# Pairwise field products with Strassen: partial sums made in PSUM, two copies for three, a new order of products, biases shared between two engines

## The chip, the cores and the metric

One core of a Trainium2 chip runs the kernel. The metric is device time in microseconds (us), the median of three runs. Engines by their names in the profile: PE (TensorE matmul), PEld (its weight loads), DVE (VectorE), ACT (ScalarE), POOL (GpSimd), SP (SyncE, which issues every DMA here).

## The reference

For each of 120 pairs of fields (i < j of 16), with x of shape [2048, 16, 256]:

```python
row_idx, col_idx = np.triu_indices(16, k=1)
p, q = x[:, row_idx], x[:, col_idx]
out = jnp.einsum('bpe,pef->bpf', p, weight) * q + bias      # weight [120, 256, 256], bias [120, 256]
```

Everything is fp32.

## The kernel before, in words

The batch is split in two blocks of 1024 columns. In a block, a *row* is one first field i with all its seconds j. Field 13 comes first, then 14, 12, 11, ... 0, so there are 30 rows in all, with 1 to 15 pairs each. The field of a row is split into a rounded part and the rest (`x_split`, HI by ACT in `round_row`, LO by DVE in `low_row`), the weights too (HI by ACT in `round_weights`, LO by POOL in `low_weights`), and a product is three fp32r matmuls of 128x512: HI·HI, HI·LO, LO·HI.

A row is worked off in *turns*. A turn has one *plain* pair: four output tiles `plain(turn, m, t)` of six matmuls each (24 matmuls). Rows of five or more pairs also have *Strassen* turns, which do a second pair by Strassen's seven products (Winograd's form, 21 matmuls) beside the plain one, 45 matmuls in all. The Strassen turns stand behind one or two *lead turns* (plain only), in which the row's sums T1 to T4 of x are made and split: DVE `sum_t1_t2`, `sum_t4_t3`, `low_t`, ACT `round_t`. Rows of fewer than five pairs (the first four of a block, 10 turns) are plain only. In all there are 94 Strassen turns and 52 plain-only ones, 20 of these in the short rows. The sums S1 to S4 of a Strassen pair's weights are made by POOL (`sum_weights`), rounded by ACT (`round_a11`, `round_a12`, `round_s4`, `round_s123`) and lowered by POOL (`low_a11`, `low_a12`, `low_s4`, `low_s123`).

PSUM has eight banks. Four (`sums`) hold the plain tiles, two per m. Four (`parts`) hold the Strassen pair: two chain banks that take turns (`R1 + s.n % 2`), in which A11, S2, S3 and A22 are accumulated, C11_BANK and P5_BANK. Between the products ACT copies the state of the chain: `copy_p1` into C11_BANK, `copy_u2` and `copy_u3` into the SBUF tiles `c12` and `c22`. DVE adds the P5 bank to these, and multiplies the four quarters of the Strassen tile by the second field into `c11`, `c21`, `c22`, `c12` (128x512 each); ACT adds their biases (`add_bias`), and SP stores four quarters of 256 KB. DVE multiplies each plain tile (`multiply`, 128x1024) into one of three `staged` buffers, POOL adds its bias, SP stores 512 KB.

Every engine runs its instructions in the order written, so a wait holds up all that stands behind it on that engine. PE's order in a Strassen turn: plain 00, S2, plain 10, S1, S3, plain 01, A12, A22, the next turn's A11 (`first_product`), plain 11, S4. POOL's: `sum_weights` and `low_a11` of the next Strassen pair, `low_a12` and `low_s4` of this one, `low_s123` of the next, `low_weights`, the two plain biases. SP's in a turn: the load of the plain weights two turns ahead, the late stores of the turn before, Strassen weights, field loads, the stores of this turn. The wait of PE on which most turns below is this one:

```python
                pe.wait_ge(a12_lo_ready, s.n + 1)
                product(C11_BANK, A12, x_part(row, 1, 0), False, True, side_done)
```

Of the kernel before, what the change touches and what calls it, by code (L numbers as in the profile page):

```python
# [21 lines left out]
STAGES = 3  # L22
# [16 lines left out]
S1, S2, S3, S4 = 3, 4, 5, 6  # L39
T1, T2, T3, T4 = 0, 1, 2, 3  # L40
R1, C11_BANK, P5_BANK = 0, 2, 3
# [10 lines left out]
class Turn:  # L52
# [9 lines left out]

    def starts(self):

        return self.after.strassen if self.after else None
# [15 lines left out]

def all_turns():
    turns, plain, strassen = [], 0, 0
    for row in range(BLOCKS * ROWS):
        blk, i = row // ROWS, row_field(row)
        seconds = list(range(FIELDS - 1, i, -1))
        leads = len(seconds) - 2 * periods(row)
        k = 0
        while seconds:
            s = None  # L90
            if k >= leads:
# [4 lines left out]
            turn.period = k - leads if s else None  # L96
# [15 lines left out]
PREPARE = 3  # L112
END_OF_ROW = {t.row: t for t in TURNS if t.last}

# [10 lines left out]
def splits_next(turn):  # L125
# [4 lines left out]
    if not periods(turn.row):  # L130
        return turn.last if row % ROWS == 1 else turn.first
    return turn.period == (3 if late_raw(row) else 0)


def finishes_split(turn):

    return splits_next(turn.before) if turn.period else (splits_next(turn) and turn.strassen is None)
# [6 lines left out]
def interaction_kernel(nc, xt, wt, bt, out):  # L144
    with ExitStack() as ctx:
# [17 lines left out]
        c11 = sbuf("c11", [P, BANK], F32)  # L163
        c21 = sbuf("c21", [P, BANK], F32)
        c12 = sbuf("c12", [P, 2, BANK], F32)
        c22 = sbuf("c22", [P, 2, BANK], F32)
# [18 lines left out]
        a11_lo_ready = sem("a11_lo_ready")  # L185
        a12_hi_ready = sem("a12_hi_ready")
        a12_lo_ready = sem("a12_lo_ready")
        s123_hi_ready = sem("s123_hi_ready")
        s123_lo_ready = sem("s123_lo_ready")
        s4_hi_ready = sem("s4_hi_ready")  # L190
        s4_lo_ready = sem("s4_lo_ready")
# [3 lines left out]
        copied = sem("copied")  # L195
        c22_added = sem("c22_added")
        c12_added = sem("c12_added")
        multiplied = sem("multiplied")
        s_multiplied = sem("s_multiplied")
        biased = sem("biased")  # L200
        s_biased = sem("s_biased")
        stored = [sem(f"stored_{s}") for s in range(STAGES)]
        c11_stored = sem("c11_stored")
        c21_stored = sem("c21_stored")
        c12_stored = [sem(f"c12_stored_{b}") for b in range(2)]
        c22_stored = [sem(f"c22_stored_{b}") for b in range(2)]
# [9 lines left out]

        def block_tile(blk, t):
            return slice(COLS * blk + BANK * t, COLS * blk + BANK * (t + 1))
# [14 lines left out]
        def _(sp):  # L233
# [6 lines left out]
            def load_strassen_weights(n):  # L240

                if n >= 2:
                    sp.wait_ge(a12_lo_ready, n - 1)
                    sp.wait_ge(s4_lo_ready, n - 1)
# [19 lines left out]
            def store_plain(u, m):  # L264
                o = CHUNKS * u.n + m
                sp.wait_ge(biased, o + 1)
# [3 lines left out]
            def store_early(u):  # L270
                sp.wait_ge(s_biased, 4 * u.n + 1)
                sp.dma_start(out_cols[:, u.pair, 0, block_tile(u.blk, 0)], c11[:]).then_inc(c11_stored, 16)
                sp.wait_ge(s_biased, 4 * u.n + 2)
                sp.dma_start(out_cols[:, u.pair, 1, block_tile(u.blk, 0)], c21[:]).then_inc(c21_stored, 16)
                sp.wait_ge(s_biased, 4 * u.n + 3)
                sp.dma_start(out_cols[:, u.pair, 1, block_tile(u.blk, 1)], c22[:, u.n % 2]
                             ).then_inc(c22_stored[u.n % 2], 16)

            def store_late(turn):
                store_plain(turn.plain, 1)  # L280
                u = turn.strassen
                if u:
                    sp.wait_ge(s_biased, 4 * u.n + 4)
                    sp.dma_start(out_cols[:, u.pair, 0, block_tile(u.blk, 1)], c12[:, u.n % 2]
                                 ).then_inc(c12_stored[u.n % 2], 16)
# [5 lines left out]
            load_weights(1)  # L291
            load_field(0, FIELDS - 1)
            load_field(0, FIELDS - 2)
            sp.dma_start(biases[:], bt).then_inc(bias_landed, 16)
            load_field(0, FIRST_FACTORS[2])
            for turn in TURNS:
                row, u, s = turn.row, turn.plain, turn.strassen
                if u.n + 2 < len(PLAIN):
                    load_weights(u.n + 2)
                if turn.before:  # L300
                    store_late(turn.before)
# [5 lines left out]

                if turn.first and 1 <= row % ROWS < ROWS - 3:
                    load_field(row // ROWS, row_field(row + 2))
                if turn.k == 1 and row_field(row) == 1:  # L310
                    load_in_turn(row, 0)
                if turn.k == 1 and row_field(row) == 0:
                    load_in_turn(row, 1)
                store_plain(u, 0)
                if s:
                    store_early(s)

                if row == ROWS - 1 and turn.before.row == row:
                    for done in (turn.before.strassen, turn.before.plain):
                        if done and done.j >= FIRST_FACTORS[2]:  # L320
                            load_field(1, done.j)
            store_late(TURNS[-1])
            for o in range(STAGES):
                sp.wait_ge(stored[o], 16 * len(range(o, CHUNKS * len(PLAIN), STAGES)))
            sp.wait_ge(c11_stored, 16 * len(STRASSEN))
            sp.wait_ge(c21_stored, 16 * len(STRASSEN))
            for b in range(2):
# [417 lines left out]
```

## Time and profile before

| | us |
|---|---|
| median of 3 runs (lowest, highest) | 1390.46 (1389.9, 1392.36) |
| the profiled execution, its own time | 1387.27 |
| its span, first to last instruction | 1385.5 |
| mean granted TensorE clock | 0.994 of full speed |
| HBM read, written | 98.69 MB, 251.66 MB (253 GB/s over the span) |

The span is what the views of the trace cover, 1.8 us less than that execution's time; the execution was 3.2 us below the median of the runs.

### The profile page before, as it was taken

How to read it: one execution, taken by the hardware profiler on the slowest of the kernel's cores; microseconds unless marked ns; L12 is line 12 of the kernel's file. 1: busy time of each engine (PE TensorE's matmuls, PEld its weight loads, DVE VectorE, ACT ScalarE, POOL GpSimd, SP SyncE). 2: the span in 40 equal slices, each digit the busy share in tenths (PEclk: the TensorE clock that was granted, in tenths of full speed). 3: DMA queues.
4: the chain of work that ended last, by engine and by line, in shares of the span. 5: the costliest groups of instructions: out<-in, count | busy, mean ns of one | idle time of the engine just before them, and what ended most of it. 6: DMA issues, size and time to landing. Idle time of an engine off the chain costs nothing.

```text
span 1385.5 us, 17696 instructions
## 1 busy us (share of the span) xinstructions
PE 1286.4 (93%) x5498; PEld 1029.4 (74%) x5498; DVE 1023.5 (74%) x1093; ACT 693.0 (50%) x1329; POOL 1072.5 (77%) x1194
## 2 busy tenths in 40 slices
PE   8798899999999999999989889999999999999998
PEld 6677677777777787877767667777777787878786
DVE  4577878777777877686675878787786778677776
ACT  2244545545545554654631445455455455546554
POOL 4677878878878887887866778788778788878875
PEclk9999999999999999999999999999999999999999
DMA  7767777767776677768877677776786766776676
GB/s 269 262 227 247 253 256 243 263 242 252 256 277 231 227 251 248 283 246 325 290 262 247 214 245 258 250 261 233 258 275 248 251 239 229 261 258 251 241 282 236
DMA packets 140509, 351.54 MB, mean 254 GB/s; under 512 B 15104, under 2 KB 15232, under 8 KB 140416
## 3 DMA queue, kind: packets, MB, share of 16 engines
q1 hardware_dynamic: 140416, 350.41, 71.8%
q8 instruction: 45, 0.74, 0.2%
q14 instruction: 48, 0.39, 0.1%
HBM read 98.69 MB, written 251.66 MB: 253 GB/s over the span
## 4 chain that ended last, share of the span: by engine, by line
POOL 40%; PE 34%; DVE 10%; issue 10%; DMA 3%; ACT 2%; SPq 0%; DVEq 0%; POOLq 0%; ACTq 0%
PE sums L343 21%; PE parts L352 14%; POOL staged L600 13%; POOL w_plain L556 5%; POOL s_raw L563 4%; POOL s_raw L565 4%; DVE staged L665 4%; POOL w_strassen L581 3%; POOL w_strassen L576 3%; POOL w_strassen L592 3%; POOL s_raw L568 3%; POOL ws_raw L571 2%; DMA w_raw<-wt 1%; DMA ws_raw<-wt 1%; DVE t_raw L654 1%
## 5 line engine op out<-in xcount | busy, mean ns | idle before, releaser
L343 PE MATMUL sums<-x_split,w_plain 128*128 128x512 f32 x3504 | 873.7, 392 | 47.4 <-DVE staged L665 38.1
L343 PEld LDWEIGHTS sums<-x_split,w_plain 128*128 128x128 f32 x3504 | 658.0, 189 | 201.7 <-DVE staged L665 38.5
L600 POOL TENSOR_SCALAR staged<-staged,biases 128x1024 f32<-128x1024 f32 x292 | 390.8, 1339 | 235.5 <-DVE staged L665 231.8
L665 DVE TENSOR_TENSOR staged<-sums,fields 128x1024 f32<-128x1024 f32 x292 | 356.0, 1221 | 122.0 <-PE sums L343 82.0
L352 PE MATMUL parts<-t_split,w_strassen 128*128 128x512 f32 x1128 | 302.8, 390 | 0.6 <-ACT c L484 0.6
L495 ACT ACTIVATE c<-c,biases 128x512 f32<-128x512 f32 x376 | 254.5, 722 | 91.1 <-DVE c L717 49.6
L352 PE MATMUL parts<-x_split,w_strassen 128*128 128x512 f32 x846 | 245.3, 398 | 43.0 <-POOL w_strassen L581 41.2
L352 PEld LDWEIGHTS parts<-t_split,w_strassen 128*128 128x128 f32 x1128 | 211.6, 188 | 46.5 <-ACT c L484 1.0
L556 POOL TENSOR_TENSOR w_plain<-w_raw,w_plain 128x512 fp32r<-128x512 f32 x146 | 193.0, 1322 | 49.9 <-ACT w_plain L422 49.9
L352 PEld LDWEIGHTS parts<-x_split,w_strassen 128*128 128x128 f32 x846 | 154.0, 188 | 97.8 <-POOL w_strassen L581 68.7
L689 DVE TENSOR_TENSOR c<-parts,c 128x512 f32<-128x512 f32 x94 | 64.8, 689 | 153.7 <-ACT c L490 153.7
L478 ACT COPY parts<-parts 128x512 f32<-128x512 f32 x94 | 53.6, 570 | 195.8 <-PE parts L352 192.9
L422 ACT CAST w_plain<-w_raw 128x512 fp32r<-128x512 f32 x146 | 90.2, 618 | 87.7 <-PE sums L343 75.1
L484 ACT COPY c<-parts 128x512 f32<-128x512 f32 x94 | 55.1, 586 | 150.3 <-PE parts L352 143.8
L630 DVE TENSOR_TENSOR x_split<-fields,x_split 128x1024 fp32r<-128x1024 f32 x60 | 90.3, 1516 | 38.4 <-ACT x_split L460 38.4
L717 DVE TENSOR_TENSOR c<-c,fields 128x512 f32<-128x512 f32 x94 | 106.2, 1130 | 3.2
L592 POOL TENSOR_TENSOR w_strassen<-s_raw,w_strassen 128x384 fp32r<-128x384 f32 x94 | 95.4, 1015 | 5.6 <-ACT w_strassen L445 5.2
L563 POOL TENSOR_TENSOR s_raw<-ws_raw 128x128 f32<-128x128 f32 x94 | 89.4, 951 | 4.7 <-DMA ws_raw<-wt 4.7
L472 ACT CAST t_split<-t_raw 128x512 fp32r<-128x512 f32 x88 | 52.3, 619 | 80.7 <-DVE t_raw L657 70.3
L490 ACT COPY c<-parts 128x512 f32<-128x512 f32 x94 | 55.2, 587 | 70.2 <-PE parts L352 70.2
L636 DVE TENSOR_TENSOR t_split<-t_raw,t_split 128x512 fp32r<-128x512 f32 x88 | 78.2, 909 | 12.4 <-ACT t_split L472 12.4
L706 DVE TENSOR_TENSOR c<-c,fields 128x512 f32<-128x512 f32 x94 | 85.8, 913 | 0.0
(26 smaller groups left out, 837.8 us busy)
## 6 DMA issues: line engine op xcount, KB each, us to landing
out<-staged SPq DMA_DIRECT2D x292, 512.0 KB, 4.3
out<-c SPq DMA_DIRECT2D x376, 256.0 KB, 3.6
w_raw<-wt SPq DMA_DIRECT2D x146, 256.0 KB, 4.0
fields<-xt SPq DMA_DIRECT2D x33, 1024.0 KB, 8.6
ws_raw<-wt SPq DMA_DIRECT2D x94, 256.0 KB, 2.8
fields<-xt SPq DMA_DIRECT2D x2, 512.0 KB, 5.9
biases<-bt SPq DMA_DIRECT2D x1, 120.0 KB, 11.4
```

What stands on the lines that cost most here:

```text
L343: mm = pe.matmul(sums[:, m, tile(t)], w_plain[:, u.n % 2, w, PLAIN_BLOCK[m][c]], x_split[:, turn.row % 2, x, c, tile(t)], start=(c == 0 an ...
L352: mm = pe.matmul(parts[:, bank], w_strassen[:, w, weights], samples(x), start=(opens and w == HI and x == HI), stop=(closes and w == LO), ...
L422: nc.scalar.copy(w_plain[:, n % 2, HI], w_raw[:, n % 2]).then_inc(w_hi_ready, 1)
L495: nc.scalar.activation(tile_of, tile_of, ACTF.Identity, bias=biases[:, column:column + 1]).then_inc(s_biased, 1)
L556: nc.gpsimd.tensor_tensor(w_plain[:, n % 2, LO], w_raw[:, n % 2], w_plain[:, n % 2, HI].bitcast(F32), ALU.subtract).then_inc(w_lo_ready, 1)
L563: nc.gpsimd.tensor_tensor(s_raw[:, 0], ws_raw[:, n % 2, A21], ws_raw[:, n % 2, A22], ALU.add).then_inc(s_summed, 1)
L592: nc.gpsimd.tensor_tensor(w_strassen[:, LO, S1:S3 + 1], s_raw[:], w_strassen[:, HI, S1:S3 + 1].bitcast(F32), ALU.subtract).then_inc(s123_l ...
L600: nc.gpsimd.tensor_scalar(staged[:, o % STAGES], staged[:, o % STAGES], 1.0, biases[:, column:column + 1], ALU.mult, ALU.add).then_inc(bia ...
L630: nc.vector.tensor_tensor(x_split[:, row % 2, LO, :, tile(t)], fields[:, slot_of(i), :, tile(t)], x_split[:, row % 2, HI, :, tile(t)].bitc ...
L665: nc.vector.tensor_tensor(staged[:, o % STAGES], sums[:, m], fields[:, slot_of(u.j), m], ALU.mult).then_inc(multiplied, 1)
L706: nc.vector.tensor_tensor(c22[:, s.n % 2], c22[:, s.n % 2], second(s, 1, 1), ALU.mult).then_inc(s_multiplied, 1)
L717: nc.vector.tensor_tensor(c12[:, s.n % 2], c12[:, s.n % 2], second(s, 0, 1), ALU.mult).then_inc(s_multiplied, 1)
```

## The change

- **Sums in PSUM.** Of the chain's states only P1 is still copied within PSUM (`copy_p1`). The product S1 (P5) is now made early into the bank that becomes C12, and ACT copies it to SBUF (`copy_p5`). DVE makes chain + p5 in PSUM twice: into C12_BANK (S4 is then accumulated on it by PE), and into the other chain bank for C22. So two copies stand for three, and all four final multiplications read PSUM.
- **New order on PE** in a Strassen turn: A11, S1, plain 00, S2, plain 10, A12, S3, plain 01, S4, A22, plain 11. A11 is no longer made in the turn before. A22 follows S4.
- **Weights.** `round_a12` and `low_a12` take A12, A22 and S4 in one instruction each and are done one turn ahead.
- **Tiles and biases.** A Strassen pair is written as two tiles of 1024 columns into `staged`, now six buffers for all tiles (two from a plain-only turn, four from a Strassen one). ACT adds the biases of plain m=0 and of both Strassen tiles (the latter in the next turn), POOL that of plain m=1. SP issues two stores of 512 KB for a Strassen pair instead of four of 256 KB, behind the store of plain m=1 of the same turn, in the next turn.
- **Plain rows use all banks.** In rows without Strassen every other turn puts its tiles into `parts` (`borrows`).
- **Order of loads and row splits.** The first short row's seconds are reversed and field 14 is loaded before 15; field loads come first in SP's turn; the four fields loaded again for block 1 follow turns 2, 3, 5 and 6 of the last row of block 0 (`RELOADED`); in that row field 1 is loaded in turn 4, not 1. In the first three rows of a block the next row is rounded in the last turn. The two halves of `low_row` stand in two turns.

The core of the diff:

```diff
-STAGES = 3
+STAGES = 6
-PREPARE = 3
+PREPARE = 7
+RELOADED = {2: START, 3: START + 1, 5: START + 2, 6: START - 1}
+def rounds_next(turn):
...
     if not periods(turn.row):
-        return turn.last if row % ROWS == 1 else turn.first
+        return turn.last if row % ROWS <= 3 else turn.first
+def borrows(turn):
+    return not periods(turn.row) and turn.plain.n % 2 == 1
...
@@ SP, each turn
+                if turn.first and 1 <= row % ROWS < ROWS - 3:
+                    load_field(row // ROWS, row_field(row + 2))
                 if u.n + 2 < len(PLAIN):
                     load_weights(u.n + 2)
-                if turn.before:
-                    store_late(turn.before)
...
+                if turn.before:
+                    store_late(turn.before)
+                store_plain(turn, 0)
+                if row == ROWS - 1 and turn.k in RELOADED:
+                    load_field(1, RELOADED[turn.k])
@@ PE, plain
                 if t == 0 and u.n > 0:
-                    pe.wait_ge(multiplied, CHUNKS * (u.n - 1) + m + 1)
+                    before = turn.before if borrows(turn.before) == borrows(turn) else turn.before.before
+                    if before:
+                        pe.wait_ge(multiplied, CHUNKS * before.plain.n + m + 1)
@@ PE, Strassen turn
+                pe.wait_ge(a11_lo_ready, s.n + 1)
+                if s.n > 0:
+                    pe.wait_ge(s_multiplied, 4 * (s.n - 1) + 2)
+                product(chain, A11, x_part(row, 0, 0), True, False, chain_done)
+                pe.wait_ge(s123_lo_ready, s.n + 1)
+                if s.n > 0:
+                    pe.wait_ge(s_multiplied, 4 * (s.n - 1) + 3)
+                product(C12_BANK, S1, t_part(T1), True, False, side_done)
+                plain(turn, 0, 0)
+                pe.wait_ge(copied, 2 * s.n + 1)
                 product(chain, S2, t_part(T2), False, False, chain_done)
                 plain(turn, 1, 0)
                 pe.wait_ge(a12_lo_ready, s.n + 1)
                 product(C11_BANK, A12, x_part(row, 1, 0), False, True, side_done)
+                pe.wait_ge(c12_added, s.n + 1)
+                product(chain, S3, t_part(T3), False, False, chain_done)
+                plain(turn, 0, 1)
+                product(C12_BANK, S4, x_part(row, 1, 1), False, True, side_done)
+                pe.wait_ge(c22_added, s.n + 1)
                 product(chain, A22, t_part(T4), False, True, chain_done)
                 plain(turn, 1, 1)
@@ ACT, Strassen turn
+                copy_p1(s)
+                copy_p5(s)
+                if turn.period > 0:
+                    add_strassen_biases(turn.before)
                 if s.n + 1 < len(STRASSEN):
                     round_a11(s.n + 1)
...
+                    round_a12(s.n + 1)
+                add_bias(turn)
@@ DVE, Strassen turn
+                    nc.vector.tensor_tensor(parts[:, C12_BANK], parts[:, chain], p5[:], ALU.add
+                                            ).then_inc(c12_added, 1)
+                    free_tile(turn.tile)
+                    nc.vector.tensor_tensor(staged[:, top, tile(0)], parts[:, C11_BANK], second(s, 0, 0), ALU.mult
+                                            ).then_inc(s_multiplied, 1)
+                    nc.vector.tensor_tensor(parts[:, other], parts[:, chain], p5[:], ALU.add).then_inc(c22_added, 1)
+                    nc.vector.tensor_tensor(staged[:, bottom, tile(1)], parts[:, other], second(s, 1, 1), ALU.mult
+                                            ).then_inc(s_multiplied, 1)
+                multiply(turn, 0)
+                    nc.vector.tensor_tensor(staged[:, top, tile(1)], parts[:, C12_BANK], second(s, 0, 1), ALU.mult
+                                            ).then_inc(s_multiplied, 1)
+                    nc.vector.tensor_tensor(staged[:, bottom, tile(0)], parts[:, chain], second(s, 1, 0), ALU.mult
+                                            ).then_inc(s_multiplied, 1)
+                multiply(turn, 1)
-    nc = bacc.Bacc("TRN2", target_bir_lowering=False, num_devices=1, dynamic_dma_scratch_size=1024)
+    nc = bacc.Bacc("TRN2", target_bir_lowering=False, num_devices=1, dynamic_dma_scratch_size=256)
```

## Rows read from the trace of the kernel before

**Rows 1.** Stretches with each engine's busy time: short rows, longer rows, by block.

```profile
core 0: us, PE busy (x) PEld busy (x) DVE busy (x) ACT busy (x) POOL busy (x), PEclk, DMA share, GB/s
8.90:79.35 70.45, 58.75 (x241) 46.74 (x240) 38.49 (x32) 16.62 (x24) 40.77 (x34) 0.95 0.74 263
79.35:696.40 617.05, 581.46 (x2498) 464.96 (x2499) 470.47 (x513) 328.25 (x641) 498.89 (x566) 1.00 0.73 257
696.40:764.25 67.85, 58.46 (x242) 46.46 (x241) 41.62 (x35) 17.34 (x24) 38.81 (x30) 0.95 0.73 256
764.25:1378.60 614.35, 580.07 (x2499) 465.41 (x2499) 468.38 (x512) 325.71 (x636) 491.44 (x559) 1.00 0.71 249
```

**Rows 2.** Timeline of the weight loads, row of field 6: start, us, what.

```profile
927.24 1.23 PEld L343 LDWEIGHTS sums<-x_split,w_plain 128*128 128x128 f32 x6 [1.30 <-DVE staged L665]
...
933.23 0.53 PEld L352 LDWEIGHTS parts<-x_split,w_strassen 128*128 128x128 f32 x3 [2.03 <-POOL w_strassen L581]
...
947.90 1.32 PEld L343 LDWEIGHTS sums<-x_split,w_plain 128*128 128x128 f32 x6
...
958.10 1.32 PEld L343 LDWEIGHTS sums<-x_split,w_plain 128*128 128x128 f32 x6
```

**Rows 3.** Stretches: a later Strassen turn, and that row's first one.

```profile
947.90:958.10 10.20, 10.20 (x47) 8.45 (x46) 7.01 (x9) 5.86 (x13) 8.34 (x12) 1.00 0.74 257
924.20:937.50 13.30, 10.81 (x47) 8.27 (x46) 10.22 (x12) 7.61 (x15) 10.60 (x12) 1.00 0.78 258
```

**Rows 4.** Waits over the whole span: who for whom, us, times, longest.

```profile
PEld parts L352 <- POOL w_strassen L581: 68.7, 61, 2.0
PEld sums L343 <- DVE staged L665: 38.5, 30, 2.3
```

**Rows 5.** Stretches around the longest gap of block 1's short rows.

```profile
720.00:724.00 4.00, 0.67 (x3) 0.21 (x2) 1.62 (x2) 2.51 (x3) 0.00 (x0) 1.00 1.03 417
724.00:728.00 4.00, 1.98 (x5) 1.63 (x6) 3.00 (x3) 0.10 (x1) 2.02 (x2) 0.54 0.49 197
```

**Rows 6.** Timeline of the same gap: start, us, what, idle before.

```profile
719.83 0.84 PE L343 MATMUL sums<-x_split,w_plain 128*128 128x512 f32 x3
721.30 1.99 ACT L460 CAST x_split<-fields 128x1024 fp32r<-128x1024 f32 x2 [5.54 <-DMA fields<-xt]
726.02 1.19 PE L343 MATMUL sums<-x_split,w_plain 128*128 128x512 f32 x2 [5.35 <-DVE staged L665]
```

**Rows 7.** Groups by line and shape: busy us, mean ns of one, idle before.

```profile
L600 POOL TENSOR_SCALAR staged<-staged,biases 128x1024 f32<-128x1024 f32 x292 | 390.8, 1339 | 235.5 <-DVE staged L665 231.8 <-DMA biases<-bt 3.7
L665 DVE TENSOR_TENSOR staged<-sums,fields 128x1024 f32<-128x1024 f32 x292 | 356.0, 1221 | 122.0 <-PE sums L343 82.0 <-DMA out<-staged 26.4 <-DMA fields<-xt 1.8
L495 ACT ACTIVATE c<-c,biases 128x512 f32<-128x512 f32 x376 | 254.5, 722 | 91.1 <-DVE c L717 49.6 <-DVE c L698 41.0 <-DVE c L706 0.4
L630 DVE TENSOR_TENSOR x_split<-fields,x_split 128x1024 fp32r<-128x1024 f32 x60 | 90.3, 1516 | 38.4 <-ACT x_split L460 38.4
L636 DVE TENSOR_TENSOR t_split<-t_raw,t_split 128x512 fp32r<-128x512 f32 x88 | 78.2, 909 | 12.4 <-ACT t_split L472 12.4
L689 DVE TENSOR_TENSOR c<-parts,c 128x512 f32<-128x512 f32 x94 | 64.8, 689 | 153.7 <-ACT c L490 153.7
L460 ACT CAST x_split<-fields 128x1024 fp32r<-128x1024 f32 x60 | 62.2, 1049 | 12.7 <-DMA fields<-xt 12.7
L478 ACT COPY parts<-parts 128x512 f32<-128x512 f32 x94 | 53.6, 570 | 195.8 <-PE parts L352 192.9 <-DVE c L703 2.8
L472 ACT CAST t_split<-t_raw 128x512 fp32r<-128x512 f32 x88 | 52.3, 619 | 80.7 <-DVE t_raw L657 70.3 <-DVE t_raw L648 10.4
L654 DVE TENSOR_TENSOR t_raw<-fields,t_raw 128x512 f32<-128x512 f32 x22 | 33.1, 1506 | 0.8
L657 DVE TENSOR_TENSOR t_raw<-fields 128x512 f32<-128x512 f32 x22 | 16.0, 729 | 0.8
```

**Rows 8.** DMA issues of the page: KB each, median us to landing.

```profile
out<-staged SPq DMA_DIRECT2D x292, 512.0 KB, 4.3
```

More of the change, by code:

```diff
@@ L61, in __init__ @@
         self.period = None
-    def starts(self):
-        return self.after.strassen if self.after else None
+        self.tile = 0
 FIRST_FACTORS = [FIELDS - 3, FIELDS - 2] + list(range(FIELDS - 4, -1, -1))
@@ L79, in periods, with leads @@
     return (pairs - 1) // 2 if pairs >= SHORTEST else 0
+def leads(row):
+    return FIELDS - 1 - row_field(row) - 2 * periods(row)
 def all_turns():
-    turns, plain, strassen = [], 0, 0
+    turns, plain, strassen, tile = [], 0, 0, 0
     for row in range(BLOCKS * ROWS):
@@ L95, in all_turns @@
             plain += 1
-            turn.period = k - leads if s else None
+            turn.period = k - leads(row) if s else None
+            turn.tile = tile
+            tile += 4 if s else 2
             if turns:
@@ L373, in _ @@
             for turn in TURNS:
-                row, s = turn.row, turn.strassen
-                coming = turn.starts()
+                row, u, s = turn.row, turn.plain, turn.strassen
                 if s is None:
@@ L675, in _ @@
                 u, s = turn.plain, turn.strassen
+                for t in range(TILES):
+                    if lowers_next(turn, t) and s:
+                        low_row(turn.row + 1, t)
                 if next_has_t(turn):
[L677 to L678 removed]
                     sum_t1_t2(turn.row + 1)
[L680 to L683 removed]
@@ L684, in _ @@
-                if next_has_t(turn):
-                    low_t(turn.row + 1, T2)
-                if s:
-                    dve.wait_ge(copied, 3 * s.n + 3)
-                    dve.wait_ge(side_done, 3 * s.n + 1)
-                    nc.vector.tensor_tensor(c22[:, s.n % 2], parts[:, P5_BANK], c22[:, s.n % 2], ALU.add
-                                            ).then_inc(c22_added, 1)
+                if turn.first and periods(turn.row):
+                    low_t(turn.row, T1)
+                    low_t(turn.row, T2)
@@ L691, in _ @@
                 wait_second(dve, u)
-                multiply(u, 0)
+                multiply(turn, 0)
+                for t in range(TILES):
+                    if lowers_next(turn, t) and s is None:
+                        low_row(turn.row + 1, t)
                 if s:
-                    wait_second(dve, s)
-                    if s.n > 0:
-                        dve.wait_ge(c11_stored, 16 * s.n)
-                    dve.wait_ge(side_done, 3 * s.n + 2)
-                    nc.vector.tensor_tensor(c11[:], parts[:, C11_BANK], second(s, 0, 0), ALU.mult
+                    dve.wait_ge(side_done, 3 * s.n + 3)
+                    nc.vector.tensor_tensor(staged[:, top, tile(1)], parts[:, C12_BANK], second(s, 0, 1), ALU.mult
```

301 lines of the change are left out of this document (119 added, 182 removed).

## The prediction

> **What bounds the kernel now.** Read first the stretches [rows 1]. PE is busy for 94% of the longer rows and 83 to 86% of the short ones, so PE sets the time, and the question is which gaps it has. A later Strassen turn without a wait gives its pitch: 45 matmuls in 10.20 us, from one weight load to the same load a turn later [rows 2, 3], 0.2267 us each. So a plain-only turn is worth 5.44, and all 146 x 24 + 94 x 21 = 5478 matmuls 1241.6. A block's short rows (10 turns) should take 54.4 and take 70.45 and 67.85; its longer rows (16 plain-only and 47 Strassen turns) 566.4, and take 617.05 and 614.35 [rows 1]. PE thus loses 16.0 + 13.4 + 50.6 + 47.9 = 128; the first matmul's 8.9 ahead of that and the 6.9 from the last weight load (1378.6) to the end of the span make up the 1385.5.
>
> Next, who causes it. In the longer rows the turns are not alike: a row's first Strassen turn takes 13.30 where a later one takes 10.20 [rows 3]. In the first one PE stands at plain 10 for DVE's multiplication (1.30) and at A12 for POOL's `low_a12` (2.03) [rows 2]; these two, summed over the span, are the first and second of all waits of the weight loads [rows 4]. POOL is busy 8.34 of 10.20 in a later turn and 10.60 of 13.30 in the first [rows 3]: it drags a backlog out of every lead turn. In the short rows the largest gap is another one: ACT, in its fixed order, waits 5.54 for a field to land before it rounds the next row, DVE and PE stand behind it, and PE idles 5.35 [rows 6]. The granted clock in the 4 us after it is 0.54 of full speed, the mean of the 2.4 GHz level and the 1.2 GHz one [rows 5], so the turn behind it is also run slowly.
>
> **The change, part by part.**
>
> *Engines.* Matmuls stay the same in number. POOL loses a plain bias of 1.34 per turn [rows 7]: 8.34 becomes 7.0. ACT loses one copy of nearly 0.6 (0.57 within PSUM [rows 7]) and four biases of 0.72; it gains three of 1024 columns. Their price isn't in the trace: twice 0.72 above, 0.72 below; the two casts of 512 and 1024 columns differ by 1.049 - 0.619 = 0.43 [rows 7], so I take 1.15. ACT: 5.86 - 0.57 - 2.89 + 3.45 = 5.9 (6.7 with twice 0.72). DVE's two adds now write PSUM, which no DVE instruction before does. Below: 0.69, as the add with one PSUM input takes [rows 7]; above, double that; ACT's PSUM-to-PSUM copy at 0.57 is the nearest row and costs no more than its other copies, so 0.69. DVE stays at 7.0 or less. No engine but PE comes near 10.20.
>
> *A later Strassen turn.* Set A11's start at 0; three matmuls take 0.68, six 1.36, and a result is there about 0.16 after its slot (three matmuls run 0.84 [rows 6]). PE: A11 to 0.68, S1 1.36, plain 00 2.72, S2 3.40, plain 10 4.76, A12 5.44, S3 6.12, plain 01 7.48, S4 8.16, A22 8.84, plain 11 10.20. ACT copies P1 0.9 to 1.5 and P5 1.6 to 2.2; S2 needs the first by 2.7. DVE adds C12 once S2 is there, 3.7 to 4.4; S3 needs it by 5.4. It multiplies C11 at 5.7, adds C22 6.4 to 7.1 (A22 needs it by 8.1), multiplies C22 to 7.8, plain m=0 to 9.0, C12 to 9.7, C21 to 10.4, plain m=1 10.5 to 11.7. The next turn needs m=0 at 11.6, C12 (for S1) at 10.9 and m=1 at 13.6. Every wait has about 1 us to spare, also with an add of 1.38. DVE is free from 11.7 to 13.9, and a `low_row` of 1.52 [rows 7] stands there. The weights' parts are a turn ahead, so the POOL wait at A12 is gone. I take 10.20 and 0.05 for chance; below 10.20 it can't go.
>
> *The loop over stores* bounds that from above. A plain m=0 tile takes the buffer of the Strassen top tile of the turn before. That tile's store stands in SP's queue behind the store of plain m=1, which waits for POOL's bias, which waits for DVE's m=1, which comes after m=0, C12 and C21. Around: 1.22 + 0.69 + 0.69 + 1.22 + 1.34 [rows 7] + 4.3 to landing [rows 8] = 9.46, with some five handovers and the first issue 10.0 (estimate). That is 0.2 short of a turn, and the wait has the 1 us above in hand. With POOL's bias slowed and the store behind weight loads it could be 10.8: 0.6 a turn over 72 later turns is 43.
>
> *A row's lead turns.* With one lead turn starting at 0: DVE ends the last m=1 at 1.5, lowers T1 and T2 (2 x 0.91) to 3.3, multiplies m=0 to 4.5, sums T4 and T3 (1.51 + 0.73) to 6.75 [rows 7]; ACT then rounds T3 and T4 (2 x 0.62) to 8.0, and only behind them copies P1, to 8.6. S2 would start at 5.44 + 2.72 = 8.16. Loss 0.5, between 0 and 1.5 as the sums go; plain 10 behind it finds m=1 done at 8.0. Ten such rows: 5. With two lead turns the copy is not behind the sums: 0.3 each for late stores, ten rows, 3. The first longer row of a block also splits itself late: in the turn before, DVE does two sums (1.8), m=0 and two `low_row` (3.0), so plain 00 starts 2 late, and then the copy behind T3 and T4 1.5: 3.5, twice 7. So 128 - 29 = 99 of the longer rows becomes 15.
>
> *Field loads.* 1 MB at 417 GB/s [rows 5] is 2.5 of the queue. A Strassen turn already moves 2.6 MB (four tiles, two weights), 6.3 at that rate. In block 0's last row five more MB come in turns 3 to 7, ahead of the stores that the loop waits for: 12.5 less some 4.5 of slack, 8; in block 1's last row one, 1.5.
>
> *Short rows.* With two sets of banks PE need not wait for the turn before, and the rounding stands behind the field's landing. Left is each row's change: `low_row` for the next row begins after m=0 at 4.2 and ends at 5.7, where PE wants it at 5.2; the second half costs as much. 0.7 each, three times: 2.1, with a wait for the last Strassen multiplications 3 in block 1. In block 0 the first weights and fields land through one queue and the next row can begin at 21.7 at best, 1.4 late; I take 4 (2 to 10). If no gap is long, nor is the clock lowered.
>
> *Ends.* The first matmul stays at 8.9. At the end, DVE's m=1 (1.22), POOL's bias and three stores of 512 KB come after the last matmul: 0.2 + 1.2 + 1.3 + 4.3 and two more stores of half a us or more, 8.1 for 6.9. The smaller DMA scratch space is used by none of SP's transfers: 0.
>
> **The sum.** 1241.6 + 8.9 + 8.1 + losses (4 + 3 + 7 + 5 + 3 + 9.5 + 72 x 0.05 = 35) = 1293.6 as span, 1295.4 as that execution's time (1.8 more), and 1298 as a median, since the profiled execution was 3.2 below the median: 6.6% less.
>
> **Rivals.**
> 1. *The store loop sets the turn*, at 10.5 to 11.2. For it: the loop is but 0.2 shorter than the turn, and a store's landing depends on what the queue holds. Against: the transfers here take 74% of the queue in such a turn [rows 3], and the loop has slack before PE waits. 72 x 0.6 = 43 more: 1338.
> 2. *The first Strassen turns keep their stall*, since the copy of P1 is behind `round_t`, or DVE's sums run long: at 2.5 for each of 22 rows, 55, less the 12 (5 + 7) counted: 1341.
> 3. *Slower.* The store loop at 11.5 or more: from (1390 - 1298) / 72 = 1.3 a turn above 10.20 the gain is gone. It would take landings of some 5.8 in place of 4.3 in every turn. Such a delay the rows show only where fields are loaded too: fields take 2.5 more.
> 4. *The banks' rotation itself costs clock.* In the short rows PE would go through all eight banks with small stops between. With the clock at its 1.2 GHz level in all of these 20 turns PE needs 109 more: 1407; in half of them 1352. Against: the longer rows use all eight banks in each turn, with stops of 1 to 2 us, at a granted clock of 1.00 [rows 1, 2], and 0.95 stands only where a gap of over 5 us was [rows 5, 6]. The Trainium skill (TensorE: Matmul & The Clock Gate, section on psum-queue depth-cycling) tells of a kernel in which cycling through banks made PE stop briefly and the clock swing; by that rule this part would cost, and the trace speaks against it.
> 5. *Nothing happens*, because the queue is the true bound: 350 MB at 417 GB/s are 840 us, so no.
>
> **Chances.** The forecast (1277 to 1320) 0.62; rival 1 0.17; rival 2 0.10; rivals 3 and 4 as slower 0.05; rival 4 in part 0.01; under 1277, with the reload and lead turns free, 0.05. Down to 1277 and up to 1335 the range leaves out about 0.05 below and 0.13 above. About 0.2% is what a measurement of this kernel can tell from no change. Faster 0.94, same 0.01, slower 0.05.
>
> **What would show it.** Right: in the stretches 94 us less idle PE in the longer rows; the waits on `low_a12` gone; later Strassen turns at 10.20; POOL's busy time in a later turn near 7.0; granted clock 1.00 in the short rows; 1.15 for ACT's bias and 0.69 for DVE's adds. Wrong: DVE's m=0 waiting for DMA in most turns (rival 1), PE waiting at S2 for the copy of P1 by over 1 us (rival 2), a clock below 1.00 without a long gap (rival 4).

## The result, and the profile after

The changed kernel takes 1336.68 us, median of four runs (1335.1 to 1340.33), against 1390.29: a ratio of 0.9615, 95% interval 0.9593 to 0.9637, so 3.9% faster. The forecast was 1298 and its range ended at 1335. The profiled execution took 1335.1 us, its span is 1333.3. Against the forecast's span of 1293.6 that is 39.7 more.

The stretches of the changed kernel, with the columns and the order of [rows 1], then the last row of block 0 (field 0), one later Strassen turn, and three short stretches inside that last row:

```profile
core 0: us, PE busy (x) PEld busy (x) DVE busy (x) ACT busy (x) POOL busy (x), PEclk, DMA share, GB/s
8.90:68.75 59.85, 56.00 (x241) 44.50 (x240) 36.86 (x30) 26.95 (x33) 28.36 (x26) 1.00 0.87 306
68.75:676.60 607.85, 583.29 (x2500) 471.26 (x2499) 426.92 (x517) 352.60 (x519) 392.40 (x455) 0.98 0.73 260
676.60:734.70 58.10, 57.22 (x241) 45.93 (x242) 35.47 (x30) 27.93 (x32) 24.72 (x20) 0.97 0.85 299
734.70:1324.80 590.10, 575.93 (x2500) 467.27 (x2498) 424.48 (x514) 349.91 (x513) 385.33 (x447) 1.00 0.72 259
...
575.60:676.60 101.00, 85.46 (x340) 68.68 (x338) 53.15 (x68) 47.51 (x71) 52.43 (x66) 0.90 0.70 247
890.30:900.50 10.20, 10.20 (x46) 8.45 (x46) 7.13 (x9) 5.91 (x10) 7.42 (x10) 1.00 0.73 260
605.15:614.17 9.02, 7.42 (x33) 5.82 (x31) 2.69 (x4) 2.34 (x5) 4.86 (x7) 1.00 0.96 333
614.20:616.60 2.40, 0.46 (x1) 0.49 (x2) 2.40 (x4) 1.17 (x2) 0.00 (x0) 0.68 0.04 17
616.60:620.80 4.20, 4.20 (x11) 3.23 (x11) 1.12 (x1) 3.47 (x6) 2.90 (x6) 0.50 0.75 203
```

By the prediction's own ideals (54.4 for a block's short rows, 566.4 for its longer ones) PE now loses 5.5, 41.5, 3.7 and 23.7, together 74 of the 128 before. The steady turn is as forecast: 10.20, PE busy in all of it, POOL 7.42 for 8.34 [rows 3]. What is left sits in few places. The last row of block 0 is worth 5.44 + 7 x 10.20 = 76.84 and takes 101.00: 24.2 of the 41.5. The weight loads show how (start, us, what, idle before; first the same load one steady turn apart, 891.48 to 901.68, then that last row):

```profile
891.48 1.32 PEld L341 LDWEIGHTS sums<-x_split,w_plain 128*128 128x128 f32 x6
...
901.68 0.41 PEld L341 LDWEIGHTS sums<-x_split,w_plain 128*128 128x128 f32 x2
...
616.11 0.93 PEld L351 LDWEIGHTS parts<-t_split,w_strassen 128*128 128x128 f32 x3 [3.96 <-issue]
...
633.42 0.93 PEld L351 LDWEIGHTS parts<-t_split,w_strassen 128*128 128x128 f32 x3 [4.54 <-issue]
...
661.34 0.93 PEld L351 LDWEIGHTS parts<-t_split,w_strassen 128*128 128x128 f32 x3 [5.06 <-issue]
...
676.65 3.39 PEld L341 LDWEIGHTS parts<-x_split,w_plain 128*128 128x128 f32 x9 [3.62 <-issue]
```

The first three are S1, the second product of a Strassen turn; it waits for the third of the four final multiplications of the turn before, and so for all that DVE does ahead of it. The four waits make 17.2 of the 24.2. The other 7.0 fits the clock, 0.90 over this row and 0.50 behind the first gap: PE is busy 85.46 with 340 matmuls that make 77.1 at the pitch. DVE's multiplications of plain m=0 in three turns of this row, and SP's issues around them (same columns):

```profile
599.81 1.22 DVE L647 TENSOR_TENSOR staged<-sums,fields 128x1024 f32<-128x1024 f32 x1 [0.65 <-DMA out<-staged]
...
614.17 1.23 DVE L647 TENSOR_TENSOR staged<-sums,fields 128x1024 f32<-128x1024 f32 x1 [4.81 <-DMA out<-staged]
...
631.48 1.23 DVE L647 TENSOR_TENSOR staged<-sums,fields 128x1024 f32<-128x1024 f32 x1 [5.39 <-DMA out<-staged]
```

```profile
594.55 1.48 SPq L285 DMA_DIRECT2D out<-staged  x2
602.24 0.33 SPq L275 DMA_DIRECT2D out<-staged  x1
602.62 0.43 SPq L263 DMA_DIRECT2D fields<-xt  x1
603.10 0.84 SPq L247 DMA_DIRECT2D w_raw<-wt  x1
603.98 0.48 SPq L253 DMA_DIRECT2D ws_raw<-wt  x1
604.61 0.50 SPq L275 DMA_DIRECT2D out<-staged  x1
605.15 1.03 SPq L285 DMA_DIRECT2D out<-staged  x2
616.61 0.33 SPq L275 DMA_DIRECT2D out<-staged  x1
616.98 0.43 SPq L263 DMA_DIRECT2D fields<-xt  x1
...
618.87 1.02 SPq L269 DMA_DIRECT2D fields<-xt  x1
...
620.81 1.22 SPq L285 DMA_DIRECT2D out<-staged  x2
```

A field load of 1 MB (L263) stands ahead of the Strassen stores (L285). DVE's m=0 at 614.17 wants the buffer of the first of them, which SP issued at 605.15: 9.0 us later, where the median store lands after 4.5 (4.3 before [rows 8]). One turn earlier, with no field ahead, it was 5.3 (594.55 to 599.81), so this load costs the store 3.7. One turn later two fields stand ahead (L263 and L269), and it is 10.7 (620.81 to 631.48). While DVE waits, the DMA engines are full: their share is 0.96 from 605.15 to 614.17, at 333 GB/s. Then they stand empty, 0.04 over 2.4 us: SP's next store, at 616.61, needs the m=0 that DVE has only just made, and its bias. Next time a field is first in line again.

The waits over the whole span (who for whom, us, times, longest):

```profile
DVE staged L647 <- DMA out<-staged: 110.0, 75, 5.9
...
PEld parts L351 <- issue: 33.3, 31, 5.1
...
PE parts L351 <- DVE staged L693: 20.6, 10, 4.7
```

Of the two that led before [rows 4] POOL's at A12 is gone and DVE's at plain 10 with it; DVE's wait for stores at a plain tile went from 26.4 [rows 7] to 110.0. Of these 75 waits 67 are at m=0 of the 72 later Strassen turns, 0.94 us in the median, and 8 in lead turns, 27.0 in all. So the loop over the six buffers takes up most of PE's spare time of about 1 us in nearly every later turn; 54 of the 72 still take no more than 10.35. And the groups whose prices were open (busy us, mean ns):

```profile
L485 ACT ACTIVATE staged<-staged,biases 128x1024 f32<-128x1024 f32 x188 | 206.0, 1146 | 0.0
L672 DVE TENSOR_TENSOR parts<-parts,p 128x512 f32<-128x512 f32 x94 | 65.4, 696 | 90.1 <-PE parts L351 89.9
L578 POOL TENSOR_SCALAR staged<-staged,biases 128x1024 f32<-128x1024 f32 x146 | 246.7, 1690 | 319.5 <-DVE staged L647 319.5
```

ACT's bias of 1024 columns is 1.15 and DVE's add into PSUM 0.70, both as taken. POOL's bias of m=1 is 1.69, not the 1.34 that I took for the loop over stores [rows 7].

### The profile page after: what moved, and what is told of

Read it like the earlier page. It is cut to its first block, busy times and chain, and to the rows that moved or that the text cites. A ratio compares the mean times of both kernels' runs of the same rounds, so it can differ in the third digit from the quotient of the medians.

```text
span 1333.3 us, 16763 instructions
## 1 busy us (share of the span) xinstructions
PE 1280.0 (96%) x5498; PEld 1034.9 (78%) x5498; DVE 926.7 (70%) x1093; ACT 763.5 (57%) x1099; POOL 833.4 (63%) x954
## 4 chain that ended last, share of the span: by engine, by line
PE 57%; DMA 17%; DVE 10%; POOL 6%; issue 6%; ACT 2%; SPq 1%; POOLq 0%; DVEq 0%; ACTq 0%
PE sums L341 31%; PE parts L351 23%; DMA out<-staged 14%; DVE staged L647 6%; POOL staged L578 4%; PE parts L341 3%; DMA w_raw<-wt 2%; ACT staged L485 2%; DVE t_raw L630 1%; POOL w_strassen L564 1%; DVE t_split L612 1%; DVE staged L693 1%; SPq L275 1%; POOL w_plain L539 1%; DVE staged L696 1%
## 5 line engine op out<-in xcount | busy, mean ns | idle before, releaser
L341 PE MATMUL sums<-x_split,w_plain 128*128 128x512 f32 x3264 | 813.5, 392 | 12.0 <-DVE staged L647 9.3
L341 PEld LDWEIGHTS sums<-x_split,w_plain 128*128 128x128 f32 x3264 | 614.1, 189 | 151.6 <-issue 18.2
L578 POOL TENSOR_SCALAR staged<-staged,biases 128x1024 f32<-128x1024 f32 x146 | 246.7, 1690 | 319.5 <-DVE staged L647 319.5
L477 ACT ACTIVATE staged<-staged,biases 128x1024 f32<-128x1024 f32 x146 | 168.2, 1152 | 117.2 <-DVE staged L647 111.9
L485 ACT ACTIVATE staged<-staged,biases 128x1024 f32<-128x1024 f32 x188 | 206.0, 1146 | 0.0
L564 POOL TENSOR_TENSOR w_strassen<-ws_raw,w_strassen 128x384 fp32r<-128x384 f32 x94 | 95.8, 1020 | 125.9 <-ACT w_strassen L433 125.8
L433 ACT CAST w_strassen<-ws_raw 128x384 fp32r<-128x384 f32 x94 | 48.4, 515 | 200.1 <-PE parts L351 200.1
L677 DVE TENSOR_TENSOR staged<-parts,fields 128x512 f32<-128x512 f32 x94 | 64.9, 691 | 120.1 <-PE parts L351 106.4
L426 ACT CAST w_strassen<-s_raw 128x384 fp32r<-128x384 f32 x94 | 48.4, 515 | 152.1 <-PE parts L351 135.0
L672 DVE TENSOR_TENSOR parts<-parts,p 128x512 f32<-128x512 f32 x94 | 65.4, 696 | 90.1 <-PE parts L351 89.9
L570 POOL TENSOR_TENSOR w_strassen<-s_raw,w_strassen 128x384 fp32r<-128x384 f32 x94 | 95.6, 1017 | 19.3 <-ACT w_strassen L426 18.4
L684 DVE TENSOR_TENSOR staged<-parts,fields 128x512 f32<-128x512 f32 x94 | 65.0, 692 | 10.6 <-DVE parts L681 0.9
L681 DVE TENSOR_TENSOR parts<-parts,p 128x512 f32<-128x512 f32 x94 | 64.9, 691 | 2.5 <-PE parts L351 2.5
L341 PE MATMUL parts<-x_split,w_plain 128*128 128x512 f32 x240 | 58.5, 400 | 6.6 <-POOL w_plain L539 3.3
```

Of the source, the lines that this page charges most:

```text
L341: mm = pe.matmul(sums[:, m, tile(t)] if own else parts[:, TILES * m + t], w_plain[:, u.n % 2, w, PLAIN_BLOCK[m][c]], x_split[:, turn.row % ...
L477: nc.scalar.activation(staged[:, o % STAGES], staged[:, o % STAGES], ACTF.Identity, bias=biases[:, CHUNKS * u.pair:CHUNKS * u.pair + 1]).t ...
L485: nc.scalar.activation(staged[:, o % STAGES], staged[:, o % STAGES], ACTF.Identity, bias=biases[:, column:column + 1]).then_inc(s_biased, 1)
L564: nc.gpsimd.tensor_tensor(w_strassen[:, LO, A12:S4 + 1], ws_raw[:, n % 2, A12:A21 + 1], w_strassen[:, HI, A12:S4 + 1].bitcast(F32), ALU.su ...
L570: nc.gpsimd.tensor_tensor(w_strassen[:, LO, S1:S3 + 1], s_raw[:], w_strassen[:, HI, S1:S3 + 1].bitcast(F32), ALU.subtract).then_inc(s123_l ...
L578: nc.gpsimd.tensor_scalar(staged[:, o % STAGES], staged[:, o % STAGES], 1.0, biases[:, column:column + 1], ALU.mult, ALU.add).then_inc(bia ...
```

## The experiments

The theory after the result: a field load ahead of the turn's stores makes them late, the loop over the six buffers turns that into a wait of DVE, and PE pays it at S1 and plain 00. The rivals: the bytes themselves are what costs; the loop binds in every turn; the banks or the order of the splits cost. Each ratio is to the kernel before on the same chip, with its 95% interval. A "loss" is what a stretch of a run's profiled execution takes over 0.2267 a matmul.

**Field loads behind the stores.** SP issues late stores, field loads, then the store of plain m=0. The same bytes move.

```diff
-                if turn.first and 1 <= row % ROWS < ROWS - 3:
-                    load_field(row // ROWS, row_field(row + 2))
...
+                if turn.before:
+                    store_late(turn.before)
+                if turn.first and 1 <= row % ROWS < ROWS - 3:
+                    load_field(row // ROWS, row_field(row + 2))
...
-                if turn.before:
-                    store_late(turn.before)
-                store_plain(turn, 0)
-
                 if row == ROWS - 1 and turn.k in RELOADED:
                     load_field(1, RELOADED[turn.k])
+                store_plain(turn, 0)
```

> All field loads are issued behind the three late stores of a turn and ahead of the plain m=0 store, one per turn in the last row of block 0 (turns 2 to 6); bytes and waits stay the same. Theory A: the store that the next m=0 waits for no longer has a field ahead of it; the last rows lose some 25 of their 32 over the ideal, the rows with two lead turns some 1.3 each of eight, so 1298 to 1308. Theory B: the bytes are the same, 1330 to 1340. Theory C: the steady loop binds, 1322 to 1335.

Measured 1293.26 us (0.9320, 0.9291 to 0.9350): 43 less than the change, and 5 below what theory A gave it. The last row of block 0 loses 6.3 for 24.2, that of block 1 2.0 for 7.4, the rows of fields 9 to 1 6.8 and 5.5 for 16.7 and 15.7. SP's issues in this kernel and DVE's m=0 behind them, in two turns of that last row:

```profile
597.50 1.41 SPq L285 DMA_DIRECT2D out<-staged  x2
598.96 1.45 SPq L263 DMA_DIRECT2D fields<-xt  x1
...
607.57 0.43 SPq L247 DMA_DIRECT2D w_raw<-wt  x1
608.05 0.79 SPq L253 DMA_DIRECT2D ws_raw<-wt  x1
609.58 0.34 SPq L275 DMA_DIRECT2D out<-staged  x1
609.97 1.51 SPq L285 DMA_DIRECT2D out<-staged  x2
611.52 1.26 SPq L269 DMA_DIRECT2D fields<-xt  x1
```

```profile
604.76 1.23 DVE L646 TENSOR_TENSOR staged<-sums,fields 128x1024 f32<-128x1024 f32 x1 [3.21 <-DMA out<-staged]
...
615.16 1.23 DVE L646 TENSOR_TENSOR staged<-sums,fields 128x1024 f32<-128x1024 f32 x1 [1.17 <-DMA out<-staged]
```

From the stores' issue to DVE's use of the first one's buffer it is 7.3 and 5.2, where 9.0 and 10.7 were seen in the change. As the bytes are the same, it is their order that costs. DVE still waits for a store at m=0 in 70 of the 72 later turns (0.82 in the median): the loop itself has not become shorter.

**Smaller reloads.** The four fields loaded again for block 1 move 64 of 1024 columns; the rest is left out.

```diff
-                sp.dma_start(fields[:, slot_of(f)], x_cols[:, f, :, block_cols(blk)]
+                cols = 64 if blk == 1 and f >= FIRST_FACTORS[2] else COLS
+                sp.dma_start(fields[:, slot_of(f), :, 0:cols], x_cols[:, f, :, COLS * blk:COLS * blk + cols]
```

> The four fields that are loaded again for block 1 move 64 of their 1024 columns (the rest is left out, so block 1 multiplies by old columns). Theory A (a field load stands ahead of the stores in the one DMA queue, and the next plain m=0 waits for one of these stores): the last row of block 0 loses what turns 4, 5, 7 and the next row's first turn wait for those four loads, some 20 of its 24 over the ideal, so 1336.7 becomes 1313 to 1319. Theory B (the transfer rate is the bound there): 3.9 MB less at 264 to 417 GB/s, 9 to 15, so 1322 to 1328. Theory C (the loop over six buffers is too long by itself): these turns still wait at S1, 1328 to 1337.

Measured 1321.66 (0.9512, 0.9473 to 0.9551). The last row of block 0 loses 8.2 for 24.2, the rows of fields 9 to 1 as much as in the change or more (18.4 in a block). So these four loads are 16 of that row's 24.2. As the time lies between theory A's and theory B's, this run alone doesn't tell bytes from order; the one above does.

**Field loads on ACT's queue.** ACT issues all of them, at the head of its turn.

```diff
+                if turn.first and 1 <= row % ROWS < ROWS - 3:
+                    load_field(row // ROWS, row_field(row + 2))
...
+                if row == ROWS - 1 and turn.k - 1 in RELOADED:
+                    load_field(1, RELOADED[turn.k - 1])
```

> All field loads but the first ones go out on ACT's DMA queue at the start of its turn, and not on SP's. Theory A: the stores have no field ahead of them in their queue, but share the transfer engines with it, so part of the gain of the run with the fields behind the stores: 1302 to 1320. Theory B: nothing, 1330 to 1340. Theory C: 1322 to 1335.

Measured 1318.47 (0.9484, 0.9462 to 0.9506): 18 of the 43 us, with DVE still 87.5 us in wait for stores. The loads left SP's queue, not the stores' way. The Trainium skill (DMA: Bandwidth & Descriptors, section "Issuing engines are not separate DMA queues") says that transfers from different engines end up interleaved on the same 16 DMA engines. The run agrees as far as it goes: another issuing engine brought 18 us, a later place in the same queue 43. As the moment of issue changed with the engine, it doesn't show how much the sharing alone costs.

**No borrowed banks.** `borrows` returns False; the short rows keep to `sums`.

> Short rows use the four banks of the plain tiles only, as before the change. Theory: the other banks are worth what PE waits for the turn before's multiplication at each of the 20 turns, some 0.3 to 0.5 each, and the gain in the short rows comes from the order of roundings and loads: 1340 to 1348. Rival: the banks carry the gain of the short rows (some 20 in all), 1353 to 1360. Second rival, cycling through all banks costs clock: faster than 1336, granted clock higher in the short rows.

Measured 1331.48 (0.9585, 0.9567 to 0.9603): no slower than the change. The expected loss didn't come. Nor did the sign of the second rival: the clock in the short rows is 0.97 in both blocks, where the change has 1.00 and 0.97. The 5 us between the two are not found again in the pair below (1269.6 and 1270.1), so the use of all banks is worth nothing here, in gain or in clock.

**Five buffers** in the kernel with field loads behind the stores (`STAGES = 5`).

> The version with the field loads behind the late stores, with five staged buffers for six, so that plain m=0 takes the buffer of the Strassen bottom tile, whose store lands one store (1.3) later than the top one's. Theory: the loop over stores is some 9.8 long with six buffers, so some 11.1 with five, and the later Strassen turns follow it at 10.9 to 11.4 in place of 10.20: 1340 to 1380. Rival: the loop is far shorter than the turn and six buffers were not needed: 1290 to 1310.

Measured 1412.47 (1.0163, 1.0146 to 1.0180), 1.6% slower than before the change, and more than either theory gave it. The later Strassen turns take 11.2 in the median, as the theory had it (47 of the 72 over 10.35, up to 14.2); the lead turns, which it left out, lose 45 more than with six buffers. Its waits:

```profile
DVE staged L683 <- DMA out<-staged: 120.8, 70, 3.3
...
PEld parts L350 <- issue: 81.1, 66, 2.5
...
DVE staged L646 <- DMA out<-staged: 79.4, 87, 3.2
```

So the loop over stores is real, and six buffers are hardly more than enough: one fewer costs 119.

**Spread loads and a later rounding of T3 and T4**, on the same kernel: the reloads in turns 2, 4, 6 and the next row, field 1 in turn 1, and in one-lead rows ACT copies P1 ahead of the two casts.

```diff
...
+                if turn.period == 0 and leads(turn.row) == 1:
+                    round_t(turn.row, T3)
+                    round_t(turn.row, T4)
                 copy_p5(s)
```

> The version with the field loads behind the late stores; in the last row of block 0 field 1 goes to turn 1, the reloads to turns 2, 4 and 6 and to the first turn of block 1; in rows with one lead turn ACT rounds T3 and T4 behind the copy of P1. Theory: two field loads in successive turns no longer add up in the loop (5 less in the last row of block 0, 2 in that of block 1), and S2 doesn't wait for the copy (0.4 in each of ten rows): 1282 to 1288. Rival: the queue is full in that row however the loads stand, and the split of T3 moves its wait to S3: 1290 to 1296.

Measured 1298.0 (0.9341, 0.9320 to 0.9361), no gain, so nearer to the rival. The waits at S2 went, and as much appeared at S1: with the loop tight, time won at one product is lost at the next.

**Strassen stores ahead of plain m=1's**, on the kernel with field loads behind. The loop then no longer goes through DVE's m=1 and POOL's bias.

```diff
             def store_late(turn):
-                store_plain(turn, 1)
                 u = turn.strassen
...
+                store_plain(turn, 1)
```

> The version with the field loads behind the late stores; SP stores the two Strassen tiles of the turn before ahead of its plain m=1 tile. Theory: the top tile's store, which the next m=0 waits for, no longer has POOL's bias and a store ahead of it, the loop gets 1.3 or more shorter and the last waits at S1 in later turns (some 10 in all) go: 1281 to 1289. Rival: the loop no longer binds there, so nothing: 1291 to 1296.

Measured 1270.1 (0.9138, 0.9120 to 0.9155), the fastest up to here and 11 below the theory's range. Its last row of block 0 in the columns of the stretches above, its waits for stores, and the busy line of its page:

```profile
562.10:640.60 78.50, 77.27 (x340) 63.30 (x339) 52.86 (x67) 47.54 (x71) 52.33 (x66) 1.00 0.88 318
```

```profile
DVE staged L646 <- DMA out<-staged: 6.7, 9, 1.6
```

```profile
PE 1253.3 (99%) x5498; PEld 1032.4 (81%) x5498; DVE 928.8 (73%) x1093; ACT 760.0 (60%) x1099; POOL 834.2 (66%) x954
```

That row takes 78.50 for 101.00, 1.7 over its ideal, with the same transfers at 318 GB/s in place of 247; the rows of fields 9 to 1 lose 0.2 a block at most. Left over the ideal are 8.8 and 1.3 in the short rows, the head and the tail.

**The same swap alone**, field loads left ahead of the stores as in the change:

> The changed kernel with one edit: the two Strassen tiles of the turn before are stored ahead of its plain m=1 tile; field loads stay ahead of the stores. Theory: a loop shorter by 1.3 to 2.4 takes up part of a field's 3.7 to 4.6 of queue; two-lead rows lose nothing more, the last rows some 10 of 32: 1300 to 1315. Rival: the place of the fields alone is the cause, so as the changed kernel, 1330 to 1340; second rival: the loop alone is the cause, so near the version with both edits: 1268 to 1280.

Measured 1297.21 (0.9333, 0.9320 to 0.9346): 39 less than the change by itself, below the theory's range. DVE's waits for stores at m=0 of a later turn fall from 67 to 8. So the swap shortens the loop, and the loads behind the stores keep the fields out of it. The two orders answer the same wait from two sides: 43 and 39 alone, 67 together.

**The swap with T3 and T4 behind the copy of P1:**

> As the run with the stores swapped, and in rows with one lead turn ACT rounds T3 and T4 behind the copy of P1. Theory: S2's wait for the copy goes (0.4 in each of ten rows) and S3 has time for the split: 3 to 4 below the swapped one, 1278 to 1286. Rival: the wait moves to S3 and nothing is gained.

Measured 1273.2 (0.9153, 0.9131 to 0.9175), no gain over 1270.1.

**The swap without borrowed banks:**

> The version with fields behind the late stores and the swapped stores, with the short rows in the four plain banks only. Theory: in-order DVE and ACT, not the banks, set the short rows, so within 3 of 1270: 1267 to 1275. Rival: PE waits for the multiplication of the turn before in each of 20 turns, 0.3 to 0.5 each: 1276 to 1282.

Measured 1269.58 (0.9137, 0.9125 to 0.9150), the same as with them.

**Parts of the change on the kernel before.** First the rounding of the next row in the last turn of the first three rows:

```diff
-        return turn.last if row % ROWS == 1 else turn.first
+        return turn.last if row % ROWS <= 3 else turn.first
```

> The kernel before, with one edit: in short rows the next row is rounded in the last turn. Theory: in-order ACT no longer waits for a field in the middle of a row, the 5 us gaps and the slower clock behind them go, and the short rows lose 16 to 20 less in all: 1370 to 1375. Rival: the order of the loads or the three buffers hold the short rows up as well, and only the one gap goes in each block: 1376 to 1384.

Measured 1381.18 (0.9941, 0.9926 to 0.9956): 9 less, not what the theory gave it, and in the rival's range. Then the bias of plain m=0 on ACT, with all else as before:

```diff
+            def plain_bias(u):
+                o = CHUNKS * u.n
+                act.wait_ge(multiplied, o + 1)
+                nc.scalar.activation(staged[:, o % STAGES], staged[:, o % STAGES], ACTF.Identity,
+                                     bias=biases[:, CHUNKS * u.pair:CHUNKS * u.pair + 1]).then_inc(biased[0], 1)
...
-                add_bias(u, 0)
                 add_bias(u, 1)
```

> The kernel before, with one edit: ACT adds the bias of plain m=0, not POOL. Theory: POOL's backlog behind two biases of 1.34 a turn is what PE waits for at A12; with 1.34 less per turn the A12 waits (53 in all) fall under 20, and ACT's extra 1.15 hides: 1350 to 1365. Rival: A12 waits because its weights are split in the same turn, behind the copies, whatever POOL carries: 1375 to 1392.

Measured 1356.88 (0.9766, 0.9743 to 0.9788): 33 less. The time is the theory's, the mechanism not. POOL's wait at A12 stayed and the one at plain 10 fell, from 38.5 [rows 4] to 12.3:

```profile
PEld parts L352 <- POOL w_strassen L589: 67.1, 60, 2.1
...
PEld sums L343 <- DVE staged L672: 12.3, 25, 0.8
```

So what the lighter POOL gave back was plain tiles done earlier, not the split weights. Then A12 and A22 rounded and lowered a turn ahead:

```diff
-                round_a12(s.n)
...
+                if s.n + 1 < len(STRASSEN):
+                    round_a12(s.n + 1)
```

> The kernel before, with one edit: A12 and A22 of the next Strassen pair are rounded and lowered in the turn before, as the change does, and not in their own turn. Theory: PE's waits at A12 (67 us of the weight loads' waits, some 52 of the span), which the move of a bias left as they were, go: 1338 to 1350. Rival: POOL, still with both plain biases, now makes these later, the staged buffers come free later and PE waits for DVE at plain 10 in their place: 1360 to 1390.

Measured 1352.59 (0.9728, 0.9705 to 0.9751): 37 less, just short of the theory. The wait at A12 is gone, the one at plain 10 stays (40.3), and the weight loads' wait for POOL's part of the plain weights grows from 7.8 to 27.0. Last, these three together:

> The kernel before with the three edits tried alone: next row rounded in the last turn of short rows, plain m=0 bias on ACT, A12 and A22 a turn ahead. Sums still in SBUF, three copies, PE's order, three staged buffers and four quarter stores as before. Theory: these three are what the change gained by, and they add up, 9 + 33 + 45: 1296 to 1312, at least as fast as the whole change (1337). Rival: without the sums in PSUM and the new order of products it stays above: 1330 to 1350.

Measured 1302.28 (0.9367, 0.9350 to 0.9385): 87 less, where the three alone give 9 + 33 + 37 = 79. With three buffers, four small Strassen tiles, the old order of products and no sum in PSUM, it is faster than the whole change.

## Why the prediction was wrong, point by point

The direction and the steady turn held. A later Strassen turn is 10.20 to 10.35 in 54 of 72, the waits at A12 and plain 10 are gone, ACT's bias is 1.15, DVE's add in PSUM 0.70, POOL 7.4 in a turn, the tail 8.5 for 8.1, the head 8.9.

**The step that failed is "Field loads"**, with what the loop over stores makes of it. I priced one at 2.5 us of queue, took off 4.5 of slack in five loads, and got 8 + 1.5 for the two last rows; with 1.6 for their lead and later turns that is 11.1. They lose 24.2 + 7.4: 20.5 more. Both parts of that working were off. The first load delays its store by 3.7, not 2.5: the 2.5 goes by the queue's best rate of 417 GB/s, and over these 9 us it moved 333. And the slack wasn't there: the loop already has DVE waiting at m=0 in 67 of the 72 later turns. So PE's weight loads wait 3.6 to 5.1 behind the loads, and the queue then stands empty until DVE has gone on, so that what it lost isn't made up. Block 0's row loses 7.0 more that fits the slower clock behind the gaps, which the sum had nowhere.

The same step left out the loads of ordinary rows. Most rows load a field in their first turn too, ahead of its stores, yet the working had 0.5 and 0.3 a row for other reasons and 0.05 a later turn: 9.9 for the rows of fields 9 to 1 of both blocks. They lose 32.4: 22.5 more. Of the 32.4, 14.0 is in the first Strassen turns of rows with two lead turns, and with the loads behind the stores it is gone. Another 9.6 is in 13 later turns that have no field ahead of their stores; with the loads behind, 6.5 of it stays, and with the swap alone 0.1. That part is the loop over stores by itself: the "1 us to spare" of a later turn was used up.

That the order of the loads and stores is the cause of both is shown: 43 us went with the loads behind the stores, 39 with the stores made early, 67 with both, while no byte changed.

**Entry rows.** I took 3.5 for each block's first longer row; they lose 0.5 each. I had misread the rule: that row is rounded in the first turn of the row before, not the last. 6 too much. **Short rows** lose 5.5 and 3.7 for 4 and 3, 2 more; for the 21.7 at which block 0's second row was to begin the working has no row, and it began at 20.4. **The tail** has 0.4. So 20.5 + 22.5 - 6 + 2 + 0.4 = 39.4 of the 39.7 between the spans.

**Rival 1** (1338) names the right loop, and its sign came: DVE's m=0 waits for DMA in most turns. But the price was a turn of 10.5 to 11.2 in all 72 later turns, and in 54 of them PE's spare time hides the wait. That 1338 is so near to 1336.7 is chance: most of the loss stands in other turns. How close the loop is the five buffers show; it was costed with POOL's bias at 1.34, which takes 1.69. **Rival 2**: the weight loads of S2 wait 0.2 to 0.7 in nine rows with one lead turn, 4.7 in all, where 0.5 was forecast for each of ten. **Rival 3** came about only with a buffer taken away: turns of 11.2 in the median, and a time above 1390. **Rival 4**: the clock is 1.00 in block 0's short rows, 0.97 in block 1's, which begin behind the wait of 3.62 us at 676.65, and with or without the borrowed banks the time is 1270.1 or 1269.6. By the rule cited for it (the Trainium skill, TensorE: Matmul & The Clock Gate, psum-queue depth-cycling) this part would have cost; no run here shows it.

**What of the whole gain is whose.** Three of its parts on the kernel before give 87 without PSUM sums and without the new order on PE; the change as it came gives 54. The new order with stores and loads rearranged gives 119 to 120. How much of the last 32 is the sums in PSUM, the new order on PE, the six buffers or the order of stores wasn't tried apart and stays open. So does why the earlier rounding gave 9 alone. For the 1.69 of POOL's bias the profile has a spread only: nine neighbours around the steady turn take 1.13 to 2.04, the last of the kernel, with DVE near its end, 1.13. That they share something with DVE is argued, not shown.

## What to carry to other kernels

Where buffers go around through one queue, don't price a prefetch by its bytes at the best rate less the queue's idle time: put it behind the stores that free a buffer somebody is waiting for, and put first the store whose buffer is wanted first. Cost the loop at the turn in which something else is issued ahead of it, not at the steady one, and look first whether somebody already waits in the steady one. And try each part of a large change alone, since a cheap three of them may give most of it.

## What the runs showed of the hardware

In the last row of block 0 the buffer of a store was in use 5.3 us after the store's issue with no field load ahead of it in the queue, 9.0 with one of 1 MB ahead and 10.7 with two; with the loads behind the stores it was 7.3 and 5.2. The DMA engines were 0.96 busy through the 9.0 and 0.04 in the 2.4 us behind it. Loads moved to a second issuing engine brought 18 of the 43 us that a change of order in the same queue did. After a wait of the weight loads of 3.96 us the granted clock was 0.50 over the next 4.2, the 1.2 GHz level; the 0.54 of [rows 5] is that level for nearly all of its 4 us, and not a mean of the two levels. DVE's add of PSUM and SBUF takes 0.70 with its result in PSUM, no more than the 0.69 with it in SBUF [rows 7]. One instruction of ACT over 1024 columns (1.15) is 0.29 cheaper than two of 512 (0.72 each).
